# Small matmuls of the identity between the last attention batch and the first expert tile

## What was changed

TensorE gets a helper that issues matmuls of the 128 x 128 identity (f32) with itself into a PSUM bank that is not in use at that time; nothing reads the results. It is called at points where TensorE waits, each call behind a wait for a semaphore count that passes inside that wait.

```diff
@@ -1290,6 +1290,11 @@
                 pe.matmul(out_, l_hi, r_hi, start=first, stop=False)
                 pe.matmul(out_, l_hi, r_lo, start=False, stop=False)
                 return pe.matmul(out_, l_lo, r_hi, start=False, stop=last)
+
+            def keep_warm(bank, count):
+
+                for _ in range(count):
+                    pe.matmul(bank[:, 0:P], ident[:, :], ident[:, :], start=True, stop=True)
 
             pe.wait_ge(ident_made, 1)
 
@@ -1409,6 +1414,12 @@
             attention_batches(pe, batch)
             mixing(B - 1, False, 2)
             mixing(B - 1, False, 3)
+            pe.wait_ge(a_out, 8 * B - 2)
+            keep_warm(mix[0], 3)
+            pe.wait_ge(a_out, 8 * B)
+            keep_warm(mix[0], 4)
+            pe.wait_ge(at_hi, NT)
+            keep_warm(mix[0], 4)
             output(NT - 1)
 
 
@@ -1422,11 +1433,21 @@
 
             def unit_products(g, u):
                 n = g * 2 + u
+                if u == 0:
+                    if not at_start(g):
+                        pe.wait_ge(l2_act, g * 6 - 3)
+                    pe.wait_ge(t2_hi, g * 4 + 2)
+                    keep_warm(keys2[0], 4)
+                    pe.wait_ge(t2_hi, g * 4 + 4)
+                    keep_warm(keys2[0], 3)
                 pe.wait_ge(t2_lo, g * 2 + 2)
                 if not at_start(g):
                     pe.wait_ge(l2_act, (n - 1) * 3)
                 for k, (ps, hi, lo) in enumerate(((keys1[u], wk1_hi, wk1_lo), (queries1[u], wq1_hi, wq1_lo),
                                                   (keys2[u], wk2_hi, wk2_lo))):
+                    if at_start(g) and u == 0:
+                        pe.wait_ge(l2_hi, k + 1)
+                        keep_warm(ps, 5 if k else 2)
                     if at_start(g):
                         pe.wait_ge(l2_lo, k + 1)
                     for m in range(2):
@@ -1438,6 +1459,11 @@
 
             def second_output(g):
                 pe.wait_ge(wp_split, 1)
+                if not at_start(g):
+                    pe.wait_ge(lg_out, g * 2)
+                for link in (7, 8, 9, 10, 11):
+                    pe.wait_ge(links, (g * 2 + 1) * LINKS + link)
+                    keep_warm(swap[0], 3 if link < 11 else 4)
                 pe.wait_ge(o_lo_done, g * 2 + 2)
                 for t in range(2):
                     for c in range(C):
@@ -1446,6 +1472,12 @@
                     last.then_inc(wp_mm, 1)
 
             def normed_turned(g):
+                pe.wait_ge(l2_done, g * 2 + 2)
+                keep_warm(swap[0], 3)
+                pe.wait_ge(bn3, g * 2 + 2)
+                keep_warm(swap[0], 4)
+                pe.wait_ge(rstd3_done, g + 1)
+                keep_warm(swap[0], 3)
                 for t in range(2):
                     pe.wait_ge(xn3_done, g * 2 + t + 1)
                     pe.wait_ge(l2_done, g * 2 + t + 1)
@@ -1483,14 +1515,21 @@
             router_logits(STEPS - 1)
 
 
+            pe.wait_ge(lg_out, NT)
+            keep_warm(keys1[0], 4)
+            for link in range(1, SHARE_STEP - 2, 3):
+                pe.wait_ge(routing, link)
+                keep_warm(keys1[0], 3)
             pe.wait_ge(routing, SHARE_STEP - 1)
             pe.wait_ge(order_made, 1)
-            pe.wait_ge(lg_out, NT)
             rows = picked[:, :, :].rearrange("p i e -> p (i e)")
             pe.matmul(swap[0][:, 0:NT * EXPERTS], before[:, :], rows, start=True, stop=True)
             pe.matmul(swap[1][:, 0:NT * EXPERTS], ones[:, :], rows, start=True, stop=True).then_inc(count_mm, 1)
 
 
+            for link in range(SHARE_STEP + 3, SLOTS_STEP - 1, 3):
+                pe.wait_ge(routing, link)
+                keep_warm(keys1[0], 3)
             for n in range(TOP * NT):
                 if n % NT == 0:
                     pe.wait_ge(routing, SLOTS_STEP - 1 + n // NT)
@@ -1535,6 +1574,7 @@
                 last.then_inc(piece_used[2 + f], 1)
 
             pe.wait_ge(routed, 1)
+            keep_warm(keys1[0], 22)
             gathered_turned(0, 0)
 
             def tile(t, par):
```

## The program it belongs to

```python
x = x + xattn(layernorm(x), ctx, ctx, mask, ...)      # 16 heads, masked softmax
x = x + attn(layernorm(x), ...)                       # second layer:
    K = exp(linear(x, Wk1, bk1)); K_cum = cumsum(K) + 1e-06
    S = cumsum(K * x) / K_cum;    Q = sigmoid(linear(x, Wq1, bq1)); O_ar = S * Q
    E = x - shift(O_ar);          K2 = sigmoid(0.02 * linear(shift(x), Wk2, bk2) / sqrt(D))
    S2 = cumsum(K2 * E);          O_ma = S2 * shift(Q2)
    return linear(O_ar + O_ma, Wproj, bproj)
x = x + ffn(layernorm(x), ...)
    weights, experts = top_k(softmax(x @ router), 2)
    out = sum over the two experts of weight * (silu(x @ gate[e]) * (x @ up[e])) @ down[e]
```

## The kernel as it stood

| | before |
|---|---|
| time, median of 3 runs | 1184.95 us (1182.6 to 1185.72) |
| profiled execution: its own time | 1184.86 us |
| profiled execution: span | 1183.1 us |
| mean granted TensorE clock | 0.945 |
| PE busy (share of the span) | 1067.8 us (90%) |
| DVE busy | 905.9 us (77%) |
| ACT busy | 590.6 us (50%) |
| POOL busy | 181.3 us (15%) |
| chain that ended last | PE 73%, DVE 16%, issue 4%, ACT 4%, DMA 2% |

### Profiler output for the unedited kernel

The page is one execution under the profiler, slowest core; times in us unless marked ns, Lnnn a source line. Parts: engine busy times, 40 slices in busy tenths (PEclk is TensorE's granted clock), DMA queues, the critical chain, the costliest instruction groups (busy, mean ns, idle before and its releaser), DMA issues.

```text
span 1183.1 us, 18095 instructions
## 1 busy us (share of the span) xinstructions
PE 1067.8 (90%) x5460; PEld 905.8 (77%) x5461; DVE 905.9 (77%) x1722; ACT 590.6 (50%) x1092; POOL 181.3 (15%) x181
## 2 busy tenths in 40 slices
PE   4999999999999999999976888745999999999991
PEld 3788888888888888888766788634788888888881
DVE  5589899998989999898978998856367765665644
ACT  3577677667767666776544223221154452452420
POOL 4511100111100111110003332231011101101100
PEclk9999999999999999999979878766999999999996
DMA  5210011110011111001012200334055555355106
GB/s 222 89 45 13 35 44 44 44 44 35 9 44 44 44 44 44 23 22 44 1 72 80 72 0 1 129 155 169 19 196 213 186 207 192 113 211 191 36 18 231
DMA packets 19443, 101.39 MB, mean 86 GB/s; under 512 B 3344, under 2 KB 3344, under 8 KB 12240
## 3 DMA queue, kind: packets, MB, share of 16 engines
q1 hardware_dynamic: 16288, 90.74, 21.3%
q0 software_dynamic: 3120, 10.23, 2.6%
HBM read 91.78 MB, written 9.18 MB: 85 GB/s over the span
## 4 chain that ended last, share of the span: by engine, by line
PE 73%; DVE 16%; issue 4%; ACT 4%; DMA 2%; POOL 0%; DVEq 0%; ACTq 0%; SPq 0%; POOLq 0%
PE proj L1290 10%; PE proj L1292 10%; PE proj L1291 10%; PE turn L1402 3%; PE gate L1290 3%; PE gate L1291 3%; PE gate L1292 3%; PE up L1292 3%; PE up L1291 3%; PE up L1290 3%; PE y_ps L1290 3%; PE y_ps L1292 3%; PE y_ps L1291 3%; PE mix L1346 3%; PE score L1392 2%
## 5 line engine op out<-in xcount | busy, mean ns | idle before, releaser
L811 DVE TENSOR_TENSOR w_lo<-w_raw,w_hi 128x2048 fp32r<-128x2048 f32 x46 | 104.0, 2290 | 43.2 <-ACT w_hi L745 37.9
L652 ACT ACTIVATE keys<-proj 64x512 fp32r<-64x512 f32 x128 | 75.8, 592 | 103.5 <-PE proj L1292 101.8
L417 POOL TENSOR_TENSOR qbd_lo<-qT,qbd_hi 32x256 fp32r<-32x256 f32 x64 | 48.7, 761 | 479.1 <-PE score L1393 458.6
L745 ACT ACTIVATE w_hi<-w_raw 128x2048 fp32r<-128x2048 f32 x48 | 90.0, 1910 | 51.2 <-PE y_ps L1292 29.3
L780 ACT ACTIVATE gate_tanh<-gate 128x512 f32<-128x512 f32 x38 | 22.7, 599 | 167.2 <-PE up L1292 167.2
L1290 PE MATMUL proj<-ctx_hi,wk_hi 128*128 128x512 f32 x256 | 101.7, 397 | 1.9 <-issue 0.8
L1290 PE MATMUL proj<-wv_hi,ctx_hi 128*128 128x512 f32 x256 | 102.8, 402 | 0.0
L1291 PE MATMUL proj<-wv_lo,ctx_hi 128*128 128x512 f32 x256 | 100.1, 391 | 0.0
L1291 PE MATMUL proj<-ctx_lo,wk_hi 128*128 128x512 f32 x256 | 100.1, 391 | 0.0
L1292 PE MATMUL proj<-wv_hi,ctx_lo 128*128 128x512 f32 x256 | 100.1, 391 | 0.0
L1292 PE MATMUL proj<-ctx_hi,wk_lo 128*128 128x512 f32 x256 | 100.0, 391 | 0.0
(11 more groups left out here) (256 smaller groups left out, 2766.0 us busy)
## 6 DMA issues: line engine op xcount, KB each, us to landing
w_raw<-in_gate_up SPq DMA_DIRECT2D x16, 2048.0 KB, 7.7
ctx_raw<-in_ctxT SPq DMA_DIRECT2D x16, 1024.0 KB, 4.8
w_raw<-in_down SPq DMA_DIRECT2D x16, 1024.0 KB, 4.8
mask_raw<-in_mask SPq DMA_DIRECT2D x32, 128.0 KB, 2.5
w_raw<-results SPq DMA_DIRECT2D x8, 512.0 KB, 7.8
resid<-in_x SPq DMA_DIRECT2D x2, 1024.0 KB, 7.8
l_raw<-in_wk SPq DMA_DIRECT2D x2, 1024.0 KB, 5.8
normed_rows<-xn SPq DMA_DIRECT2D x8, 256.0 KB, 6.6
```

The lines of the kernel that those rows point to most:

```text
L652: nc.scalar.activation(keys[own, j, half, :], proj[u % 2][own, :], ACT.Copy).then_inc(kv_hi, 1)
L745: nc.scalar.activation(hi, raw, ACT.Copy).then_inc(piece_hi[n], 1)
L811: return nc.vector.tensor_tensor(out_lo, whole, hi.bitcast(F32), ALU.subtract)
```

## Measured

Run time went down by 0.5%.

| | before | after |
|---|---|---|
| time, median of 6 runs each | 1183.49 us (1182.6 to 1185.72) | 1177.53 us (1176.6 to 1179.64) |
| ratio after / before, 95% interval | | 0.995 (0.9936 to 0.9964) |
| profiled execution: own time / span | 1184.86 / 1183.1 us | 1176.63 / 1174.9 us |
| mean granted TensorE clock | 0.945 | 0.981 |
| PE busy | 1067.8 us (90%) | 1098.3 us (93%) |

The change saves 5.96 us by the medians.

The account below looks back on a forecast made before the run. The prediction took a serial chain between engines, with TensorE at half clock after its waits, as the bound. Its terms summed to 12 us, less 3 us for queueing: 9 us of gain, 1176 us, range 1171 to 1183.

Parts of the forecast that it names:

- Attention output at full clock: Last attention output, 12 matmuls nearly all slow: 2.0 us gained, passed on whole since the 6.95 us load follows that output.
- Last output projection: Last output projection of the second layer: 14 slow matmuls at 0.2 us less each, 2.8 us gained.
- Transposes and router logits: Behind the last output projection: half of the 3.43 us of logits and some of the transposes, 2.3 us gained.
- Slot matmuls: Slot matmuls in the routing, 3.62 us long: 1.4 us gained, since their second half waits for VectorE.
- First expert tile: First expert tile: its transposes and 12 slow gate matmuls, 2.7 us gained.
- Turn between two steps: A turn between two recurrent steps of the second layer: 0.8 us gained; the steps between are VectorE's and give nothing.
- Off for queueing: Where the clock is still low, added groups of three delay real work by 1 to 2 us in places: 3 us off.

## Afterwards

### Why the prediction came out nearly right, and which terms failed

The forecast was 1176 us, 9 us of gain; measured were 1177.5 us and 6 us.

The main cause of the outcome is the one forecast: TensorE's clock. The added matmuls raise the granted clock between the last attention batch and the first expert tile, and the matmuls of 512 columns on the serial chain there start 0.23 us apart instead of 0.43. Shown directly: with all the added waits but none of the matmuls the kernel took 1185.1 us, as the one before beside it (1185.2 us, ratio 1.0001, 0.9991 to 1.001). With the matmuls ahead of the last attention output alone it gained 2.7 us, with those from the last output projection on alone 2.5 us.

The Trainium skill, "TensorE: Matmul & The Clock Gate", section "What's actually happening", calls the throttled state the default one, which activity releases. The traces here agree, with a mean granted clock of 0.945 before and 0.981 after.

Term by term, by the lead, that is, by how much sooner an event comes in the changed kernel's profile than in the one before. Its first 2.3 us arise ahead of all added matmuls and are not counted here.

- Attention output at full clock, forecast 2.0 us: the lead grows by 2.04 us there, and it arrives at the end, since the next weight load waits for that output (2.7 us of gain with these matmuls alone, the next term included). Right.
- Not forecast, 0.7 us of lead in the same part: the first keys of the second unit come earlier, and so does GpSimd's product with them. It no longer overlaps VectorE's scan, which took 2.05 us before and 1.16 after. That stretch (630 to 640 us) was granted 0.83 of the clock before, 1.00 after, and 1.00 also with the matmuls ahead of the last attention output alone, so none have to stand right there.
- Last output projection, forecast 2.8 us: its 24 matmuls end 2.85 us sooner relative to their start. Right.
- Transposes and router logits, forecast 2.3 us: **this term failed, it is worth nothing here.** TensorE did its part; the logits reach VectorE 1.7 us further ahead than the projection's result had (lead 8.56 against 6.86 us). But VectorE's next two operations with two tensor inputs, 128x64 each, then last 2.05 and 3.60 us: they end where the two parts of a weight split on GpSimd end. The split follows the normalised rows, not the logits, and starts 6.86 us sooner (774.30 against 781.16). The first operation took 0.35 us before, because it came just at the end of the first part; the second took 3.60 us before and after. Behind it the lead is 6.86 us again. With the split moved behind the routing both took 0.23 us and the routing ended 7.2 us sooner, which shows that the split was the gate; the kernel still took 1177.5 us, as the first gate matmul then waited for the split. The prediction followed the chain over logits and took no note of a 128x64 operation of 3.6 us in it.
- Slot matmuls, forecast 1.4 us: 1.28. First expert tile, forecast 2.7 us: 0.4 before its first gate matmul and 2.45 in it. But 1.64 us are lost in the second tile, for which the forecast had no term: the clock falls there for about eight matmuls (0.83 granted over 10 us), as it did not before. Of the seven kernels profiled with some or all of the added waits it fell there in two, so part of it may be chance.
- Turn between two steps, forecast 0.8 us: 0. The lead is 5.04 us at the first state product of the recurrent steps and 5.07 at the end of their last. Both traces show VectorE busy with sums and a reciprocal until it can take the turned rows. The chain of waits named TensorE's transposes only as one of two things that ended close together.
- Off for queueing, 3 us: the added matmuls hold real work up by 1.06 us at the projection and 1.43 us at the counting matmuls, 2.5 us in all. Right in kind and size. Leaving out the three groups ahead of the counting matmuls gave 1176.2 us (ratio 0.9931, against 0.995 with them), and there the matmuls waited 0.3 us instead of 1.5. Ahead of the projections it is another matter: with one matmul for three or four the kernel took 1180.4 us (ratio 0.9968). In the one profile of it the last projection begins at half clock and loses 0.44 us, and the gathered rows' transposes start 1.2 us later behind slow added matmuls; where the rest of the loss in the median arises is not shown.

What the forecast overstated is thus the logits and the turn (3.1 us) and the second tile (1.6 us); the scan (0.7 us) goes the other way, and the queueing was 0.5 us less. That makes 3.5 us less gain than the 9 forecast, 5.5 us. Small differences in the other terms add 0.4, and the profiles show 5.9 us (8.2 less 2.3) where 5.96 were measured. The total lies nearer to the forecast than its terms do, as what was lost at the logits, the turn and the second tile was in part made up for by the scan, which the forecast lacked, and by less queueing: that part is luck.

### What to carry to other kernels

Where TensorE is one link in a serial chain, idle-time matmuls can pay, but price each group at half clock (0.45 us a 128x128 f32 matmul here) against the time to the next real one. Leave it out where it would overrun without the clock being needed behind it, as ahead of the two counting matmuls (1.5 us of delay here). Before counting a gain that TensorE hands to VectorE, look at how long VectorE's next operations last for their size. One that is many times too long may be waiting for GpSimd, as the 3.60 us one was here, and an earlier start then only makes the wait longer.

### What the runs showed of the hardware

- **A small VectorE operation behind a GpSimd one waits for its end.** 128x64 operations with two SBUF inputs took 0.23 us without GpSimd work beside them, 0.35, 2.05 and 3.60 with it and, in the kernel with the waits alone, 4.43 us, while reductions and a reciprocal of one input ran through at 0.20 to 0.22 us beside the same GpSimd work. The Trainium skill, "SBUF — State Buffer", section "SBUF: two separate sides", calls the pair of ports that the two engines share an exclusive lock and not a split of bandwidth, with the later one fully blocked; the durations here agree. A start 0.4 us later can so delay the routing by far more: with the waits alone L1146 began at 785.78 instead of 785.40, took 4.43 us instead of 0.35, and the routing ended at 807.86 instead of 806.54 (its whole span was only 0.3 us longer, 1183.4 against 1183.1).
- **An added matmul is two passes**, 0.116 us each at full clock (18 in 2.08 us before the first keys) and 0.223 at half (18 in 4.01 us before the counting matmuls).
- **The clock falls at different places in similar executions.** In the second expert tile it fell in the changed kernel (8 matmuls) and in the one with only the groups from the last projection on, and in none of the other six profiles. After VectorE's 4 us of statistics near 590 us, ahead of all added matmuls, it was granted 0.83 in the stretch from 590 to 600 us in four profiles (before, waits alone, attention groups alone, late groups alone) and 1.00 in the four with the full set or nearly so. The four at 0.83 have VectorE's first score operation at 55.99 us or later, the others at 55.88 or earlier, so a shift in the start by 0.1 us may decide it. Whether the change has a part in that shift was not tried. Of the 2.3 us by which the two profiled executions differ ahead of the added matmuls, 0.2 are there when the statistics start (587.05 against 586.85), 1.6 come right behind them, and 0.5 in the last mixing matmuls near 609 us, where the kernel before falls to half clock (16 of them take 3.04 us against 2.56).
- The Trainium skill, "TensorE: Matmul & The Clock Gate", section "What's actually happening", says that the clock's monitor is free-running and does not restart with the kernel, so that the number of slow matmuls varies from run to run. No kernel here was profiled twice, so no run here shows that: the last projection began with 14 slow matmuls both in the kernel before and in the one with the waits alone, and with about 8 where ten added passes stood ahead of it.
